# A fused two-layer block on one core: another order of the same work on the five engines

## The chip, the cores and the metric

The kernel runs on one core of one Trainium2 chip. The core has five engines that take instructions in order, each from its own stream: TensorE (PE; its weight loads are shown apart as PEld), VectorE (DVE), ScalarE (ACT), GpSimd (POOL) and SyncE (SP), which here issues all DMAs. The metric is the time of one execution on the device in microseconds (us), the median of the runs; lower is better.

## The reference

The input x has 8 sequences (batches) of 512 tokens of 256 channels. Four blocks follow each other, each as `x = x + layernorm(block(layernorm(x)))`:

- attention with 16 heads of 16 channels, keys and values from a 128-wide projection of the tokens, a rotary part of 32 channels that all heads share, and a causal softmax;
- a dense layer 256 to 1024 to 256, whose two weights are `w * scale` with `w` rounded to -1, 0 or 1 (ternary) and `scale` the mean absolute value of a row, with a low-rank term `gate * (x v^T b^T u^T)` added to the first product, and a squared relu between them;
- a mixer: a projection of the tokens, a short causal convolution, `cos` and `sin` of the result at 8 angles, running sums along the 512 tokens (`cumsum`) with decaying weights, products of the sums with the queries, a gate and an output projection;
- a dense layer 256 to 1024 to 256 with relu and biases.

## The kernel before

The work of each batch is cut into named items, each a few instructions on one engine or on several. Four chains hold them in the order in which each chain must run (`chains`, L145 to L153):

- `a`, the attention: token transposes (`xT`), projections (`ckv`, `q`, `k`, `v`), the scores in 40 tiles (`S0` to `S39`), their transposes (`T0` to `T39`), the products with the values (`PV`), the turning back (`OT`), and the output (`attnT`, `out`). A score tile is a product on PE (L948), a sum with a running minimum on DVE (L1439), an exponential on ACT (L1203), a transpose on PE (L956) and a copy out of PSUM on ACT (L1210) or DVE (L1378).
- `d`, both dense layers and the projections of the mixer. For the second dense layer of a batch: `oout` (the mixer's output projection on PE, L883), then statistics (`oystats`, `gstats` on ACT, L1146, with a power on POOL, L752), the sum with the residual (`osum` on DVE, L1359), the normalized tokens (`gnorm` on ACT, L1137), their transposes (`gxT` on PE, L865, and the copies on ACT, L1130), then `gc` (L873) and `gproj` (L883). `gystats` adds the bias on DVE (L1547) and takes statistics on ACT. `fc`, `fproj` are the same of the first dense layer; its `fproj` is a run of 64 products on PE (L883).
- `m`, the mixer: `turn` and `frac` bring the angles into one turn (L1261 on ACT in the first and the last batch, L1497 and L1507 on DVE), `fold`, `cos` and `sin` are ACT's waves (L1266, L1270, L1273; 8 of each in a batch), `scan` is DVE's running sum (L1516; 32 in a batch), `mix` the product with the queries (L1525), `gather` sums over partitions on PE (L1042; four in a batch), `gate` and `silu` (L1530, L1534) end it on DVE.
- `p`, what prepares the weights once: `ternary` (L1301 on ACT, L810 to L825 on POOL), 16 steps `prep` (products and transposes on PE with copies by ACT, L1313 to L1321, or DVE, L1573), `tables` and `means`.

`PARTS` says which items have instructions on which engine. `MERGE` holds a table per engine, written by hand or by a program: `a3 p a2` means three items of chain `a`, then one of `p`, then two of `a`. `merged` (L224) turns it into the engine's list of items, and each engine runs its list strictly in that order. The order between engines is kept by semaphores: each item waits for the semaphores of the items whose results or buffers it needs, whatever the tables say. So while batch b is in its attention, the dense layer and the mixer of batch b-1 and the last layer of batch b-2 run between its items.

`run` (L594) walks the list. It calls `prepare` for items of chain `p`, and before the first item that is of neither `a` nor `p` it calls `between`, which waits until all prepared weights are there: on PE and ACT for the loads, all `prep` steps, DVE's and POOL's steps, on DVE for the `prep` steps (L1105, L1324, L1603).

SP's list has the DMAs. Of the attention it has `pieces` (the queries and keys, cut into three bf16 parts, to memory), `fetch` (the next batch's tokens) and `group0` to `group3` (six DMAs each, L642, that bring the parts back in another layout; `S0`, `S10`, `S20` and `S30` wait for them). Of the mixer it has `kv`, `pw`, `rates`, `ratio`, `inv`. Each DMA waits in SP's stream for its data, and all later DMAs stand behind it. `group2` and `group3` wait for the score tiles 9 and 19 on PE; `pw4` to `pw7` wait for DVE's scans (the wait is at L294, in the helper `need`).

ACT holds one set of function tables. The exponential and the tanh are in one, the sine in another; the program's builder puts an ACT_TABLE_LOAD ahead of an activation whose function is not in the set held.

Of the kernel before, what the change touches and what calls it, by code (L numbers as in the profile page):

```python
# [14 lines left out]
B, T, D = 8, 512, 256  # L15
# [88 lines left out]
def head_items(b):  # L104
    return steps(b, [("fstats", 0), ("fstats", 1), ("fnorm", 0), ("fxT", 0), ("fnorm", 1), ("fxT", 1)]) if b < B else []
# [33 lines left out]
def steps(b, items):  # L139

    named = [(i, 0) if isinstance(i, str) else i for i in items]
    return [(b + i.endswith("+"), i.rstrip("+"), n) for i, n in named]


def chains():  # L145

    dense = head_items(0) + first_dense_items(0) + steps(0, [("late", n) for n in range(3)]) + head_items(1)
    for b in range(1, B):
        dense += first_dense_items(b) + second_dense_items(b - 1)
    return {"a": steps(0, ["stats", "centre", "norm", "xT"]) + sum((attention_items(b) for b in range(B)), []),  # L150
            "d": dense + second_dense_items(B - 1),
            "m": sum((mixer_items(b) for b in range(B)), []),
            "p": steps(0, [("ternary", n) for n in range(4)] + [("prep", n) for n in range(16)] + [("tables", n) for n in range(5)] + ["means"])}  # L153

PARTS = {
    "pe": "xT ckv q qr k kr v base S T PV OT attnT out fxT fc fproj zxT z total query gather oout gxT gc gproj prep",
    "act": "ystats fstats fystats zstats oystats gstats gystats centre norm xT q k v S T PV attnT fnorm fxT fc znorm zxT z weights query turn fold cos sin silu gnorm gxT gc gsum ternary prep",
    "dve": "stats ckv q qr k kr base S T OT sum fsum z weights ratio total rates turn frac scan mix gate silu "  # L160
           "osum gystats ternary prep tables means late",
    "pool": "stats q k ystats fstats fc fystats zstats oystats gstats gystats gsum ternary tables late",
    "sp": "fetch pieces group z kv ratio rates pw inv gsum",
}
# [1 line left out]

MERGE = {
# [12 lines left out]
    "act":  # L180
# [16 lines left out]
    "dve":  # L197
# [13 lines left out]
    "pool":  # L211
# [6 lines left out]
}  # L218


# [81 lines left out]
def sandwich_kernel(nc, x, w_kv_down, w_k_up, w_v_up, w_q, w_q_rope, w_k_rope, w_o, fast_b, w_fc, w_proj, u, v,  # L302
# [3 lines left out]
    with ExitStack() as ctx:  # L306
        def sb(name, shape):
            return ctx.enter_context(nc.sbuf_tensor(name, shape, F32))
# [74 lines left out]
        means = sb("means", [P, 4, TT])  # L383
# [24 lines left out]
        base = part(TT * (TT + 1) // 2 * P)  # L408
# [13 lines left out]
        ckv = part(T)  # L422
# [9 lines left out]
        total = zc[:, 0, 0:P]  # L432
# [8 lines left out]
        PV = 3  # L441
# [150 lines left out]
            return MH * (rep // RL * 2 * RL + half * RL + rep % RL + 1)  # L592

        def run(order, do, prepare, between):  # L594
            passed = False
            for chain, b, item, n in order:
                if chain == "p":
                    prepare(item, n)
                    continue
                if chain != "a" and not passed:  # L600
                    between()
                    passed = True
                do(b, item, n)

        def base_of(t):
            return base[:, t * (t + 1) // 2 * P:(t + 1) * (t + 2) // 2 * P]
# [15 lines left out]
        def _(sp):  # L622
# [59 lines left out]
            def do(b, item, n):  # L682
# [49 lines left out]
                if item == "gsum":  # L732
                    need(sp, g_sum, b, n + 1)
                    sp.dma_start(out[b, n * T // 2:(n + 1) * T // 2].rearrange("(t p) d -> p t d", p=P), x3[:, half_of(n)]
                                 ).then_inc(*stored.one)

            run(merged("sp"), do, lambda item, n: None, lambda: None)
            need(sp, stored, B - 1, 2)

# [958 lines left out]
```

## Time and profile before

| what | before |
|---|---|
| median of 3 runs | 1407.65 us (1405.14, 1407.65, 3031.54) |
| the profiled execution, from its first to its last instruction (span) | 1405.9 us |
| instructions in the profile | 23146 |
| PE, DVE, ACT, POOL busy in the span | 87%, 77%, 75%, 24% |
| mean granted clock of TensorE | 0.936 of 2.4 GHz |

The profile gives no own time for the profiled execution beside its span. The median of the runs is 1.75 us above the span, which stands for what lies around it. Busy shares are of the whole span; a busy PE is not one at its peak, since a product lasts twice as long at a granted clock of 1.2 GHz as at 2.4 GHz.

### The profile page before, as it was taken

The page shows a single profiled execution, that of the slowest core. Times are in us where ns is not written, and L with a number is a line of the kernel's source. Part 1 is how long each engine was busy: PE and PEld are TensorE (multiplying, and loading weights), DVE is VectorE, ACT ScalarE, POOL GpSimd, SP SyncE. Part 2 cuts the span into 40 slices and gives each one's busy share as a digit, 9 for nine tenths or more (in the row PEclk, how much of TensorE's full clock was granted, in tenths as well). Part 3 has the DMA queues.
Part 4 walks back from the last instruction along what each step waited for, and adds up shares of the span by engine and source line. Part 5 has one row for each costly group of instructions (what it writes and reads, how often), then busy time and mean ns, then how long its engine had stood idle before and what let it go on. Part 6 is the DMA issues. An engine that isn't in the chain of part 4 may idle for free.

```text
span 1405.9 us, 23146 instructions
## 1 busy us (share of the span) xinstructions
PE 1216.6 (87%) x8060; PEld 778.2 (55%) x8060; DVE 1089.1 (77%) x2259; ACT 1052.2 (75%) x2103; POOL 333.9 (24%) x317
## 2 busy tenths in 40 slices
PE   5889885999899988998799989999899988977347
PEld 2575653465556754675556755666566655534224
DVE  3683388788788979889788989898688988887830
ACT  4675788797959878797859888788949887458522
POOL 3944110520133102320124112310133110510101
PEclk9799996999999999999999999999999999998669
DMA  8504141514142123521333041523151140031100
GB/s 254 113 9 102 27 130 42 115 31 116 46 102 72 23 75 88 126 46 41 98 91 82 24 128 28 132 44 103 38 120 38 26 131 28 23 96 50 37 0 15
DMA packets 72084, 101.65 MB, mean 72 GB/s; under 512 B 10640, under 2 KB 44064, under 8 KB 71968
## 3 DMA queue, kind: packets, MB, share of 16 engines
q1 hardware_dynamic: 71968, 100.16, 27.3%
q8 instruction: 66, 1.08, 0.3%
q14 instruction: 50, 0.41, 0.1%
HBM read 74.44 MB, written 25.69 MB: 71 GB/s over the span
## 4 chain that ended last, share of the span: by engine, by line
PE 54%; DVE 16%; ACT 16%; issue 6%; POOL 5%; SPq 1%; DMA 1%; POOLq 0%; DVEq 0%; ACTq 0%
PE ps L873 19%; PE ps L883 15%; PE ps L956 5%; DVE work L1516 4%; ACT work L1203 4%; PE ps L1042 4%; DVE work L1439 3%; PE ps L974 3%; PE ps L948 3%; ACT work L1210 3%; DVE work L1507 2%; ACT xnd L1146 2%; DVE work L1525 2%; PE ps L865 1%; DVE work L1394 1%
## 5 line engine op out<-in xcount | busy, mean ns | idle before, releaser
L1516 DVE TENSOR_TENSOR_SCAN work<-work 128x512 f32<-128x512 f32 x256 | 313.1, 1255 | 39.5 <-ACT work L1270 37.8
L1203 ACT ACTIVATE work<-work 128x384 f32<-128x384 f32 (+3 forms) x512 | 264.4, 559 | 54.6 <-DVE work L1439 52.7
L1439 DVE CUSTOM_DVE_ANT_0 work<-ps,work 128x384 f32<-128x384 f32 (+3 forms) x512 | 228.0, 486 | 90.8 <-PE ps L948 87.0
L752 POOL TENSOR_TENSOR later_norms<-later_norms,singles 128x2 f32<-128x2 f32 x112 | 97.0, 867 | 768.9 <-ACT xnd L1146 465.4
L956 PE MATMUL ps<-ident,work 128*128 128x128 f32 x1280 | 203.4, 285 | 21.4 <-DVE work L1439 10.2
L956 PEld LDWEIGHTS ps<-ident,work 128*128 128x128 f32 x1280 | 151.8, 145 | 84.5 <-issue 35.3
L1210 ACT COPY work<-ps 128x512 f32<-128x512 f32 x300 | 169.9, 573 | 7.8 <-PE ps L956 7.3
L1525 DVE TENSOR_TENSOR work<-work 128x1024 f32<-128x1024 f32 x128 | 160.0, 1250 | 4.3
L948 PE MATMUL ps<-work 96*128 96x384 bf16 (+3 forms) x512 | 124.1, 310 | 38.7 <-ACT work L1210 32.1
L873 PE MATMUL ps<-led_xTd,wf 128*128 128x512 f32 x256 | 120.3, 621 | 3.9 <-issue 3.9
L873 PE MATMUL ps<-led_xTd,wfc 128*128 128x512 f32 x256 | 118.0, 596 | 0.0
L883 PE MATMUL ps<-wpr,hid 128*128 128x256 f32 x512 | 115.4, 385 | 2.5 <-POOL hid L772 2.5
L883 PE MATMUL ps<-wf,hid 128*128 128x256 f32 x512 | 114.8, 385 | 0.8 <-issue 0.8
L883 PEld LDWEIGHTS ps<-wf,hid 128*128 128x128 f32 x512 | 98.7, 194 | 15.9 <-issue 2.5
L883 PEld LDWEIGHTS ps<-wpr,hid 128*128 128x128 f32 x512 | 97.4, 193 | 17.2 <-POOL hid L772 3.6
L1507 DVE SCALAR_TENSOR_TENSOR work<-work,smalls 128x512 f32<-128x512 f32 x128 | 95.2, 785 | 6.4 <-ACT work L1261 4.8
L772 POOL TENSOR_TENSOR hid<-hid 128x512 f32<-128x512 f32 x64 | 79.8, 1259 | 84.6 <-ACT hid L1225 84.5
L1266 ACT ACTIVATE work<-work 128x1024 f32<-128x1024 f32 x64 | 67.1, 1055 | 40.3 <-DVE work L1507 40.1
L974 PE MATMUL ps<-work 128*32 128x128 f32 x2560 | 94.8, 288 | 0.0
L1042 PE MATMUL ps<-work,sel 128*32 128x512 f32 x512 | 67.2, 646 | 31.7 <-DVE work L1525 31.6
L948 PEld LDWEIGHTS ps<-work 96*128 96x128 bf16 x512 | 42.7, 99 | 93.2 <-ACT work L1210 43.1
L873 PEld LDWEIGHTS ps<-led_xTd,wf 128*128 128x128 f32 x256 | 49.4, 199 | 62.2 <-issue 62.1
(176 smaller groups left out, 1950.7 us busy)
## 6 DMA issues: line engine op xcount, KB each, us to landing
work<-values SPq DMA_DIRECT2D x64, 256.0 KB, 3.1
work<-ratios SPq DMA_DIRECT2D x64, 256.0 KB, 3.2
scratch<-work SPq DMA_DIRECT2D x32, 384.0 KB, 4.7
work<-scratch SPq DMA_DIRECT2D x64, 192.0 KB, 3.9
work<-scratch SPq DMA_DIRECT2D x64, 128.0 KB, 4.2
x_in<-x SPq DMA_DIRECT2D x8, 512.0 KB, 6.7
work<-scratch SPq DMA_DIRECT2D x64, 64.0 KB, 4.3
values<-work SPq DMA_DIRECT2D x16, 256.0 KB, 3.2
```

The costliest lines, as they stand in the source:

```text
L873: i = mm(dst, l, r, start=j == 0, stop=j == len(pairs) - 1)
L883: i = mm(ps[:, bank(b, name), t * D:(t + 1) * D], lhs[:, j, tt * P:(tt + 1) * P], rhs[:, j, :], start=j == 0, stop=j == n_k - 1)
L948: i = mm(out_of(b, name)[:, at:at + nk], stack[0:SROWS, hg % 2, 0, j, qt * P:(qt + 1) * P], stack[0:SROWS, hg % 2, 1, j, 0:nk], start=True ...
L956: i = tr(ps[:, bank(b, name), t * P:(t + 1) * P], sc[:, n % 4, t * P:(t + 1) * P], ident[:])
L974: i = mm(ps[32 * j:32 * j + 32, PV, qt * P:(qt + 1) * P], v_all[:, v0:v0 + 32], pt[:, (hg * UNITS + u) % 6, at + t * P:at + (t + 1) * P], ...
L1042: i = mm(ps[l * W:(l + 1) * W, bank(b, f"mem{quad}"), :], sel[:], ring[:, at, m, :], start=half == 0 and m == 0, stop=half == 1 and m == M ...
L1203: i = s_.activation(part_of, part_of, ACT.Exp, scale=-1.0, bias=nmax[:, row:row + 1])
L1210: s_.copy(pt[:, n % 6, 0:nk], out_of(b, name)[:, 0:nk]).then_inc(*drains(b, name))
L1439: i = v_.tensor_tensor_reduce(sc[:, n % 4, at:at + nk], out_of(b, name)[:, at:at + nk], base_of(qt), -SCORE_SCALE, BIG, ALU.add, ALU.min, ...
L1507: i = v_.scalar_tensor_tensor(ring[:, SIN_HALF[r], m, :], kvr[:, slot, :], turns[:, r, m:m + 1], whole[:, COS_HALF[r], m, :], ALU.mult, AL ...
L1516: v_.tensor_tensor_scan(ring[:, at, m, :], pwr[:, slot, :], ring[:, at, m, :], 0.0, ALU.mult, ALU.add).then_inc(*scanned.one)
L1525: v_.tensor_tensor(both, both, qc[:, half * MH:(half + 1) * MH], ALU.mult).then_inc(*mixed.one)
```

## The change

No instruction of the program text, no buffer and no semaphore wait of an item is changed. The tables of all five engines are replaced: of 1224 items of PE 178 stand elsewhere relative to the rest, of ACT's 1516 it is 357, of DVE's 1453 it is 339, of POOL's 244 it is 9, and of SP's 248 it is 60. The wait of `between` becomes an item `ready`, the last of chain `p`, with a place in the tables of PE, ACT and DVE. Cut to the lines that matter (of the tables the first lines, which have the preparation in them):

```diff
-            "p": steps(0, [("ternary", n) for n in range(4)] + [("prep", n) for n in range(16)] + [("tables", n) for n in range(5)] + ["means"])}
+            "p": steps(0, [("ternary", n) for n in range(4)] + [("prep", n) for n in range(16)] + [("tables", n) for n in range(5)] + ["means", "ready"])}
...
 MERGE = {
     "pe":
-        "a5 p a3 p a6 p4 a34 p a24 p a31 p3 a6 p a p a p a p a p a5 d a2 d a2 d a4 d6 a3 d a6 d a3 d a6 d a12 "
+        "a14 p6 a29 p a28 p a6 p a6 p2 a11 p a16 p a2 p a p2 a5 p d a2 d a d2 a3 d3 a2 d2 a3 d a5 d a4 d a2 "
...
     "act":
-        "a3 p a2 p a2 p4 a2 p6 a80 p a12 p2 a p2 a2 p a2 p a p d3 a3 d2 a d a2 d7 a3 d a6 d a3 d3 a6 d a3 d "
+        "a4 p a5 p7 a12 p a25 p a3 p a14 p a3 p a15 p a4 p a7 p a12 p a3 p4 d3 a3 d3 a3 d7 a3 d a5 d a2 d a2 "
...
     "dve":
-        "a p8 a34 p a21 p a21 p a9 p9 a7 p2 a2 p2 a p2 a3 m a24 d a4 d a19 d a2 d a4 d a2 d a2 d a4 d a2 d2 "
+        "a8 p3 a12 p3 a5 p2 a12 p2 a p a27 p2 a p a18 p6 a9 p3 a p2 a2 p a22 p a d a m a5 d a20 d2 a2 d a3 d "
...
     "sp":
-        "d a14 d2 m3 d m5 d2 m9 a7 d m4 d2 m3 d m6 a3 m a2 m3 d3 a2 d2 m d m6 d m6 a m a4 m3 d3 a2 d m4 d2 m4 "
+        "a2 d a11 d2 m3 d m2 d m2 a m9 a3 m a3 d2 a d2 m5 d m7 a5 d m4 a2 m d3 m2 d2 m d m6 a m a2 m2 a m d "
...
         def run(order, do, prepare, between):
-            passed = False
             for chain, b, item, n in order:
-                if chain == "p":
+                if item == "ready":
+                    between()
+                elif chain == "p":
                     prepare(item, n)
-                    continue
-                if chain != "a" and not passed:
-                    between()
-                    passed = True
-                do(b, item, n)
+                else:
+                    do(b, item, n)
```

Written out, the places of the tables that the prediction speaks of (batch b's attention is a*b*, and so on; items without an instruction on the engine are left out):

```
place                     before                                             after
ACT, start                ternary0 a0:q0 a0:q1                                a0:q0 ternary0 a0:q1
ACT, a0:S36 to a0:S37     S36 prep8 a1:centre S37                             S36 a1:centre S37 (prep8 stands ahead of a0:S27)
ACT, a1:S30 to a1:S37     S30 T27 S31 T28 turn2 S32 T29 S33 T30 turn3 ...     S30 T27 m0:fold0 d0:query3 S31 T28 S32 T29 S33 T30 ...
                          S36 T33 fold0 fold1 cos0 centre cos1 sin0 ...       S36 T33 fold1 cos0 cos1 centre sin0 ...
SP, group3 of a1          ahead of d0:z0                                      behind d0:z0, ratio0, kv0-3, pw0, rates0, pw1, pw2
SP, other groups          a3 0,1 behind m1:pw4; a4 0,1 behind m2:pw4;          a2 0 behind m0:pw7; a2 3 behind d1:z0; a4 1 behind m2:pw6;
                          a5 0,1 behind m3:pw5; a6 1 behind m4:pw6;           a5 1 behind m3:pw7; a6 0 behind m4:kv7, inv0;
                          a7 2,3 behind m5:pw7                                a7 1 behind m5:pw5; a7 3 behind m5:pw7
ACT, m1 last waves        cos6 cos7 sin6 sin7 a3:S19                          cos6 cos7 sin6 a3:S19 T16 sin7 d2:fystats0 a3:S20
ACT, m2 last waves        cos6 cos7 sin6 sin7 ... a4:S18                      cos6 cos7 sin6 a4:S17 T14 d3:fystats0 sin7 ... a4:S18
ACT, d2:gnorm0 to gnorm1  gnorm0 fold1 a5:norm ystats0 ystats1 gxT0 gnorm1    gnorm0 ystats0 gxT0 gnorm1 (a5:norm is ahead of gstats1)
PE, d3:oout to gxT0       oout S39 T36 T37 T38 gxT0                           oout T34 S38 T35 PV9 S39 T36 T37 gxT0
PE, d5:oout               PV11 oout OT3 attnT gxT0                            S39 oout T36 T37 T38 T39 PV10 PV11 OT3 attnT gxT0
DVE, a7:S39               S39 m5:silu turn0 frac0 turn1 frac1 of m6           silu, turn0, frac0, turn1 stand ahead of S39
DVE, m7 middle            gystats0 of d6 after frac5, gystats1 after scan15   both after mix7, ahead of gate0
PE, ready and between     ahead of d0:fxT0                                    the same
DVE, ready and between    behind a0:sum1, ahead of a1:ckv                     behind a1:S5, ahead of a1:T2 and d0:fsum0
ACT, ready and between    behind prep15, ahead of d0:fstats0                  the same
```

## Rows read from the trace of the kernel before

**Rows 1.** Windows: us, each engine's busy time (instructions), PEclk, DMA share, GB/s

```profile
0.00:102.00 102.00, 77.13 (x685) 51.52 (x686) 63.40 (x224) 64.51 (x141) 64.56 (x57) 0.90 0.49 130
...
300.00:1142.00 842.00, 787.96 (x5552) 507.79 (x5551) 722.30 (x1539) 690.75 (x1398) 175.28 (x168) 0.97 0.29 75
1142.00:1350.00 208.00, 146.15 (x615) 85.80 (x613) 173.10 (x194) 125.89 (x226) 36.66 (x32) 0.84 0.15 46
```

**Rows 2.** The waits of TensorE: in total, times, longest

```profile
PE ps L865 <- ACT xnd L1137: 38.7, 13, 7.4
```

**Rows 3.** Timeline, all engines: start us, us, what, instructions, idle before

```profile
18.29 4.77 PE L873 MATMUL ps<-xTa,wq 128*128 128x512 f32 x8
...
20.07 0.42 ACT L1301 ACTIVATE wpr<-work 128x256 f32<-128x256 f32 x1 [5.47 <-DMA work<-v]
...
23.28 1.04 ACT L1189 CAST work<-ps 128x512 bf16<-128x512 f32 x2
...
24.72 0.61 POOL L761 CAST work<-xna 128x512 bf16<-128x512 f32 x1 [0.27 <-DVE xna L1385]
```

**Rows 4.** The timeline of ACT, end of the first batch's scores

```profile
91.17 0.58 ACT L1318 COPY wfc<-ps 128x512 f32<-128x512 f32 x1 [2.38 <-PE ps L1095]
```

**Rows 5.** The timeline of ACT, second batch's scores and the first waves

```profile
204.90 1.33 ACT L1261 ACTIVATE work<-work,smalls 128x512 int32<-128x512 f32 x2
...
214.11 2.00 ACT L1266 ACTIVATE work<-work 128x1024 f32<-128x1024 f32 x2
```

**Rows 6.** The timeline of TensorE, the same stretch

```profile
201.46 0.38 PE L948 MATMUL ps<-work 96*128 96x512 bf16 x1 [1.33 <-ACT work L1210]
...
231.71 0.61 PE L948 MATMUL ps<-work 96*128 96x256 bf16 x2 [11.67 <-ACT work L1210]
```

**Rows 7.** The timeline of SP, the first batch's rates

```profile
195.32 1.98 SPq L717 DMA_DIRECT2D rates<-work  x4
```

**Rows 8.** Line 642, the group loads: ns of one issue; landing

```profile
L642 SPq DMA_DIRECT2D work<-scratch x192: 302/421/1749, 38.0 to 1103.7; - x192
...
DMA to landing us min/median/max: 2.9/4.2/6.3
```

**Rows 9.** ACT's lines, loads ahead of a cosine: count, busy, mean, idle

```profile
L1270 ACT ACT_TABLE_LOAD x15 | 19.2, 1283 | 0.3
```

**Rows 10.** The timeline of ACT at the last waves of the second batch's mixer

```profile
466.15 1.99 ACT L1273 ACTIVATE work<-work 128x1024 f32<-128x1024 f32 x2
468.16 1.28 ACT L1203 ACT_TABLE_LOAD   x1
469.45 0.91 ACT L1203 ACTIVATE work<-work 128x256 f32<-128x256 f32 x2
```

**Rows 11.** The timeline of TensorE, the same place

```profile
464.14 6.21 PE L883 MATMUL ps<-wpr,hid 128*128 128x256 f32 x28
```

**Rows 12.** The timeline of TensorE, three of the waits of rows 2

```profile
695.44 1.12 PE L865 MATMUL ps<-ident,xnd 128*128 128x128 f32 x4 [4.91 <-ACT xnd L1137]
...
837.67 1.11 PE L865 MATMUL ps<-ident,xnd 128*128 128x128 f32 x4 [2.05 <-ACT xnd L1137]
...
1157.09 1.12 PE L865 MATMUL ps<-ident,xnd 128*128 128x128 f32 x4 [4.53 <-ACT xnd L1137]
```

**Rows 13.** The lines of DVE: count, busy, mean ns, idle before

```profile
L1507 DVE SCALAR_TENSOR_TENSOR work<-work,smalls 128x512 f32<-128x512 f32 x128 | 95.2, 785 | 6.4 <-ACT work L1261 4.8 <-DVE x L1359 0.2
L1497 DVE TENSOR_SCALAR work<-work,smalls 128x512 int32<-128x512 f32 x96 | 46.7, 528 | 6.0 <-DMA work<-values 3.2 <-PE ps L1042 1.5 <-DVE x L1359 1.2
...
L1547 DVE TENSOR_TENSOR xnd<-ps,b2r 128x512 f32<-128x512 f32 x16 | 11.0, 686 | 46.5 <-PE ps L883 46.5
...
L1534 DVE SCALAR_TENSOR_TENSOR work<-work 128x1024 f32<-128x1024 f32 x8 | 9.8, 1221 | 2.5 <-ACT work L1277 2.5
```

**Rows 14.** The timeline of DVE, the middle of the last batch's mixer

```profile
1313.14 0.69 DVE L1530 TENSOR_TENSOR work<-ps,work 128x512 f32<-128x512 f32 x1 [3.10 <-PE ps L1042]
```

**Rows 15.** The waits of SP's queue: in total, times, longest

```profile
SPq L294 <- DVE work L1516: 207.4, 27, 22.5
```

More of the change, by code:

```diff
@@ L152, in chains @@
             "m": sum((mixer_items(b) for b in range(B)), []),
-            "p": steps(0, [("ternary", n) for n in range(4)] + [("prep", n) for n in range(16)] + [("tables", n) for n in range(5)] + ["means"])}
+            "p": steps(0, [("ternary", n) for n in range(4)] + [("prep", n) for n in range(16)] + [("tables", n) for n in range(5)] + ["means", "ready"])}
 PARTS = {
-    "pe": "xT ckv q qr k kr v base S T PV OT attnT out fxT fc fproj zxT z total query gather oout gxT gc gproj prep",
-    "act": "ystats fstats fystats zstats oystats gstats gystats centre norm xT q k v S T PV attnT fnorm fxT fc znorm zxT z weights query turn fold cos sin silu gnorm gxT gc gsum ternary prep",
+    "pe": "xT ckv q qr k kr v base S T PV OT attnT out fxT fc fproj zxT z total query gather oout gxT gc gproj prep ready",
+    "act": "ystats fstats fystats zstats oystats gstats gystats centre norm xT q k v S T PV attnT fnorm fxT fc znorm zxT z weights query turn fold cos sin silu gnorm gxT gc gsum ternary prep ready",
     "dve": "stats ckv q qr k kr base S T OT sum fsum z weights ratio total rates turn frac scan mix gate silu "
-           "osum gystats ternary prep tables means late",
+           "osum gystats ternary prep tables means late ready",
     "pool": "stats q k ystats fstats fc fystats zstats oystats gstats gystats gsum ternary tables late",
```

81 rows, old and new, of the table MERGE are left out of this document.

## The prediction

> **What bounds the kernel now.** I read the windows by stage first, then the waits of each engine, then the timelines at the longest waits; the chain that ended last is cut into nearly two thousand short pieces by the interleaving and names no single stage. The reader is to see three regimes in the windows [rows 1]. In the first 102 us no engine is busy for more than 77.13: the weights are prepared, the first attention runs alone, and one engine waits for the next. From 300 to 1142 TensorE is the bound: it is busy for 788 of 842 us, DVE for 722 and ACT for 691; its idle time is 54 us in all. From 1142 to 1350 no attention is left to fill in, and DVE is the busiest with 173.1 of 208; TensorE has 146.15, and its granted clock falls to 0.84. So an order can give back at most the 54 us of the middle with what its stalls cost in clock (0.97 of full speed means 842 x 0.03 x 2 = 51 us at 1.2 GHz, about 25 us lost), the 35 us in which DVE idles behind it, and part of the start. The waits that an order can cure are of one kind: TensorE at the transposes behind a layernorm, 38.7 us in 13 times, the longest single sort [rows 2].
>
> The change moves many items by little. Ahead of the last score tile of every batch TensorE has the same items in both tables, but for four preparation steps in the first batch and one `gxT` in batch 6; on ACT and DVE at most four items differ. So the stages stand where they stood, and I price the places where the two tables part at a wait that the trace shows.
>
> **Part by part,** as a change of the profiled execution (span 1405.9).
>
> The item `ready` costs nothing. On PE and ACT its place is that of the old wait. On DVE it moves some twenty items back, but there the first item behind the old wait, `ckv` of the second batch, needs a product that PE issues only after the last preparation step in both tables. Bounds: 0 either way.
>
> The start: ACT held the first copies of the queries behind the sixteen absolute sums of `ternary0` (20.07 to 23.28), and now does the first one ahead of them. That query product is half of a run of 4.77 us from 18.29, so it is there at 20.7; the copy takes half of 1.04; the sums start at 21.2 in place of 20.07 and end at 24.4, 1.15 later. POOL stands behind these sums with all its pieces; it had 0.27 of waiting for DVE ahead of its first piece at 24.72, so it loses 0.9 [rows 3]. The pieces, their round trip through memory and the first score tile follow: **+0.9**.
>
> End of the first batch's scores: ACT waited 2.38 us at 91.17 for preparation step 8, ahead of the centring and `S37` [rows 4]. The step now stands far earlier on both engines, where ACT waits for PE again, with slack behind it. Bounds 0 and -2.4; half: **-1.2**.
>
> The second batch: TensorE idles 11.67 us ahead of `S39` while ACT runs the first waves of the mixer [rows 6]. Of ACT's items between `S30` and `S37` two `turn` of 1.33 leave; one copy (0.58 by the like of it [rows 4]) joins, and the `fold` that comes out of the wave (1.0 [rows 5]) stays in this stretch: -2.1. Against it, SP now issues this batch's `group3` behind `rates0` and two `pw`. The rates were issued at 195.32, in 1.98 [rows 7]; two more issues and six of a group at 0.42, and a landing of 4.2 [rows 8], make 204.9, where `S30` started at 201.46 [rows 6]: up to 3.4 late. Bounds -2.1 and +1.3; I take **0**, since the two terms are of one size.
>
> ACT's table loads: the program text is the same, but a load goes wherever the function's set changes in ACT's order. The trace has 15 ahead of a cosine [rows 9], and counting the changes in the old table gives the trace's number for each line. In the new one the last waves of batches 1 and 2 are cut by a score tile: a change to the exponential and one back, twice, so 4 loads more. Each is 1.283 us: 5.1 in all on ACT. While they run TensorE has the run of 64 products of `fproj` before it: 28 of them took 6.21 [rows 11], 64 take 14.2. If that cover is gone, all 5.1 shows; bounds 0 and +5.1. One of four: **+1.3**. On the price of a load: the sine ends at 468.14, the load runs from 468.16 to 469.44 and the exponential starts at 469.45 [rows 10], so 1.28 is all that it costs here. The Trainium skill (ScalarE: Activation LUTs, "What ACT_TABLE_LOAD costs") adds a drain of about 1.38 us to the 1.283 of the load for every change of set, 2.66 together; by it the four would be 10.6, one of four +2.7, and the sum 1.4 higher. No such drain stands in the rows, so the sum goes without it.
>
> The waits behind layernorms [rows 12]: in batch 2's last layer (4.91) one `fold` of 1.0 and some statistics of the next tokens leave ACT between the two `gnorm`: bounds 0 and -4.9, taken -1.0. In batch 3's (2.05) a product with the values and a score tile more stand between `oout` and `gxT`: bounds 0 and -2.05, half, -1.0. In batch 5's (4.53) `oout` moves ahead of the last four transposes and two products with the values: the wait can go whole, but it lies in the stretch where DVE is the bound; bounds 0 and -4.5, half, -2.2. Together **-4.2**. What is late next is the same statistics on ACT, a little earlier. Where a stall goes, the slow clock behind it goes too: 25 us lost beside 54 idle is 0.46 for each us, **-1.9**.
>
> The tail: ahead of the last score tile of the last batch DVE now has `silu` (1.221), two `turn` (each two of 0.528) and one `frac` (two of 0.785) that stood behind it [rows 13]: 1.2 + 2.1 + 1.6 = 4.9 us less in the stretch that DVE bounds. DVE idles 120 of 842 us in the stretch ahead, some 7 in 50, so there is room for them. Bounds 0 and -4.9; DVE is busy for 83% of the tail [rows 1]: **-4.1**. In the middle of the last mixer DVE waits 3.10 us at `gate` for PE [rows 14]; the two bias additions of 0.686 [rows 13] that stood ahead now stand in that wait: **-1.4**, bounds 0 and -1.4.
>
> Sum: 0.9 - 1.2 + 0 + 1.3 - 4.2 - 1.9 - 4.1 - 1.4 = -10.6, so a span of 1395.3. The median of the runs was 1.75 above the span: **1397 us**, 0.8% less. All lower ends together (-2.4, -2.1, -11.5 for the waits with -5.3 of clock, -6.3 for the tail, +0.9) make 1381, all upper ends (0.9, 1.3, 5.1) 1415.
>
> **The rivals.** One: the table cures much more than I can pair. A third of the middle's 54 us idle and 25 of clock, and of DVE's 35 in the tail, is 38 us: 1370. For it: waits of this kind are spread over all batches, and 339 to 357 items of DVE and ACT move. Against: the same items stand ahead of each batch's end, and the moves that I could pair go both ways. Chance 0.18.
>
> Two: the forecast's gains are taken up on the way. The loads show whole (+3.8), the tail does not profit (+5.5), the slow clock stays (+1.9): 1408. For it: the old order had covered most waits, and DVE's idle time is the sort that moves from one place to the next. Chance 0.27.
>
> Three, on the other side: SP. Its stream is strict, and the new table sets eight group loads behind mixer DMAs that wait for DVE's scans or sums. Such a wait took 207.4 us in 27 times, 7.7 each [rows 15]. When a group lands after PE's turn (for the first at 201.46), PE, DVE and ACT all stand, since the scores feed the three. Late by 7.7 in four of the eight, that is +31: 1428. It decides where the scan is not done 7 us (six issues and a landing) ahead of the tile. For it: the first of them is late by my own working. Against: the old table had such places too, and the groups of the other batches stand some ten tiles ahead of their use. Chance 0.10.
>
> **How the numbers follow.** The forecast has 0.45, and its own range is 1381 to 1405. What tells from no change for this kernel is about 2%, 28 us: 1379.5 and 1435.8 are the bounds. Faster is the first rival, 0.18. Slower is the third with its worse half and what I do not see, 0.09; the rest of it ends within 2%. Same is 0.73. The range goes from 1374, half way into the first rival, to 1424, most of the way to the third.
>
> **What would show it.** Right: the first `S0` later by about 1 us; 37 table loads on ACT; no wait of 2.4 at preparation step 8; the `gxT` wait of batch 5 gone and batch 2's down by 1 or more; the last score tile to the end shorter by 5. Wrong: `group3` of the second batch landing before 201, loads that stop PE, or a window from 300 to 1142 whose TensorE idle differs from 54 by more than 15 either way; that last would mean that the unpaired moves, not these places, made the time.

## The result and the profile after

The changed kernel took 1456.24 us (median of 4 runs) against 1406.45 of the kernel before on the same chip: 1.0359 times as long, 95% interval 1.0335 to 1.0382. One of the runs of before, of 3031.54 us, is in the median and not in this ratio. The forecast was 1397 with a range of 1374 to 1424, so the sign was wrong. The profiled execution has a span of 1456.1 us, 50.2 more, with the same work: PE has the same 8060 instructions, and ACT has 2107 in place of 2103, four table loads more.

The windows of the profile after, in the stages of [rows 1]:

```profile
0.00:102.00 102.00, 75.97 (x632) 48.77 (x636) 62.26 (x218) 64.47 (x140) 64.55 (x57) 0.90 0.49 130
300.00:1142.00 842.00, 761.91 (x5135) 483.86 (x5134) 676.71 (x1433) 661.98 (x1316) 173.03 (x165) 0.96 0.28 70
```

In the middle TensorE idles 842 - 761.9 = 80 us where it idled 54, and gets through 5135 products in place of 5552. The prediction named that window as the place that would show its reading wrong, from a difference of 15 on.

To find the place I took from both traces the moments at which each batch's first score tile starts and its last one ends on PE, and call what lies between a score stretch. Its lengths in us, with those of four experiments that follow:

| | start to a0 | a0 | a1 | a2 | a3 | a4 | a5 | a6 | a7 | a1 to a7 | between, in all | tail, to PE's last |
|---|---|---|---|---|---|---|---|---|---|---|---|---|
| before | 45.2 | 45.5 | 93.1 | 92.1 | 88.9 | 89.2 | 90.1 | 96.3 | 89.8 | 639.6 | 411.9 | 256.2 |
| after | 47.0 | 49.8 | 95.0 | 99.1 | 97.5 | 92.9 | 94.2 | 103.4 | 93.6 | 675.7 | 428.8 | 247.2 |
| e3 | 45.9 | 49.8 | 94.4 | 91.2 | 89.4 | 89.2 | 89.1 | 97.9 | 88.5 | 639.6 | 422.3 | 255.3 |
| e13 | 44.7 | 46.1 | 95.0 | 99.6 | 97.4 | 94.0 | 94.7 | 101.2 | 92.6 | 674.5 | 419.4 | 255.9 |
| e5 | 47.0 | 49.9 | 93.7 | 108.5 | 103.9 | 102.2 | 104.3 | 115.5 | 99.6 | 727.6 | 423.5 | 249.8 |
| e9 | 46.9 | 49.8 | 97.9 | 101.1 | 95.7 | 97.1 | 93.7 | 103.5 | 92.8 | 681.8 | 427.0 | 252.0 |

After against before: +1.8 to the first tile, +4.3 in the first batch's scores, +36.1 in the other seven stretches, +16.9 between them, -9.0 in the tail: +50.1. No stretch stands out; all seven are longer, by 2 to 9.

What a stretch loses is seen in its windows. The columns are those of [rows 1]; batches 3 and 6, then the sum over the seven. Before:

```profile
422.50:511.50 89.00, 83.09 (x699) 56.26 (x698) 79.17 (x193) 80.98 (x162) 17.11 (x17) 1.00 0.16 37
...
897.20:993.50 96.30, 89.45 (x705) 58.91 (x705) 86.58 (x218) 81.71 (x173) 15.91 (x17) 0.96 0.23 63
...
sum 639.70, PE 580.58 PEld 385.52 DVE 548.95 ACT 559.78 POOL 113.91; mean PE 82.94 PEld 55.07 DVE 78.42 ACT 79.97 POOL 16.27
```

After:

```profile
440.80:538.30 97.50, 87.29 (x698) 57.61 (x698) 76.21 (x195) 82.14 (x163) 19.80 (x17) 0.96 0.16 40
...
944.30:1047.70 103.40, 93.00 (x708) 61.02 (x709) 80.71 (x208) 82.99 (x175) 16.44 (x17) 0.93 0.25 68
...
sum 675.70, PE 591.89 PEld 386.51 DVE 535.22 ACT 558.68 POOL 112.29; mean PE 84.56 PEld 55.22 DVE 76.46 ACT 79.81 POOL 16.04
```

TensorE's instruction counts in the seven windows are nearly those of before (4744 in all in place of 4756). TensorE idles 83.8 us in place of 59.1, +24.7, and is busy 11.3 longer with these few products less. Part of the second is the clock: by the traces' records of the granted clock, TensorE is busy at 1.2 GHz for 37.1 us of the seven stretches in place of 23.1, and half of these 14.0 us, 7.0, is the most that this can cost. The other 4 us are not explained. How the clock comes in is seen in this piece of batch 3's stretch. Windows after:

```profile
510.00:518.30 8.30, 5.40 (x60) 3.67 (x60) 7.80 (x24) 5.55 (x13) 0.00 (x0) 0.98 0.00 0
518.30:526.40 8.10, 7.94 (x62) 4.22 (x62) 3.13 (x7) 6.84 (x15) 0.70 (x1) 0.60 0.01 2
526.40:534.50 8.10, 7.31 (x72) 4.58 (x69) 5.50 (x27) 6.17 (x13) 0.03 (x1) 1.00 0.01 3
```

And TensorE's timeline there:

```profile
515.65 0.60 PE L953 MATMUL ps<-ident,work 128*128 128x128 f32 x4
516.94 0.39 PE L945 MATMUL ps<-work 96*128 96x512 bf16 x1 [0.69 <-ACT work L1207]
518.35 1.11 PE L953 MATMUL ps<-ident,work 128*128 128x128 f32 x4 [1.01 <-DVE work L1436]
...
526.66 0.61 PE L953 MATMUL ps<-ident,work 128*128 128x128 f32 x4
```

In the first window PE is busy for 5.40 of 8.30 us; in the second its mean clock is 0.60 of 2.4 GHz, so most of it ran at 1.2, and the four transposes of a tile take 1.11 where they took 0.60. DVE is busy there for only 3.13 of 8.10 us.

The waits have no single author. The waits of TensorE and one of DVE, over the whole execution before, in total, times, longest:

```profile
PE ps L948 <- ACT work L1210: 32.1, 35, 11.7
...
PE ps L956 <- DVE work L1439: 10.2, 17, 1.9
PE ps L956 <- ACT work L1210: 9.6, 16, 1.8
...
DVE work L1439 <- PE ps L948: 87.0, 72, 11.7
```

After (the line of [rows 2] is the second):

```profile
PE ps L945 <- ACT work L1207: 41.0, 54, 11.0
PE ps L862 <- ACT xnd L1134: 34.2, 18, 5.6
...
PE ps L953 <- DVE work L1436: 15.0, 27, 2.2
PE ps L953 <- ACT work L1207: 12.4, 14, 2.3
...
PE ps L945 <- DMA work<-scratch: 6.3, 3, 4.2
...
DVE work L1436 <- PE ps L945: 120.5, 113, 11.0
```

In the program a score tile and a transpose each need a free PSUM bank. The score tile gets it when ACT has copied an earlier transposed tile out (L945), the transpose when DVE or ACT has passed over the tile that held it (L953). These three lines are 51.9 us in 68 times before and 68.4 in 95 after: more waits, each of about 0.7 us. They grow by 16.5, two thirds of the 24.7; the rest is spread over small lines. They are the ring in which the tiles go round the three engines, and it is closed: DVE's wait for score products goes from 87.0 us in 72 times to 120.5 in 113.

### The profile page after: what moved, and what is told of

Same layout as the page of the kernel before. It is cut to its first block, busy times and chain, and to the rows that moved or that the text cites. A ratio compares the mean times of both kernels' runs of the same rounds, so it can differ in the third digit from the quotient of the medians.

```text
span 1456.1 us, 23147 instructions
## 1 busy us (share of the span) xinstructions
PE 1237.0 (85%) x8060; PEld 780.2 (54%) x8060; DVE 1085.4 (75%) x2259; ACT 1058.5 (73%) x2107; POOL 333.2 (23%) x317
## 4 chain that ended last, share of the span: by engine, by line
PE 51%; ACT 18%; DVE 17%; issue 8%; POOL 3%; DMA 2%; SPq 1%; DVEq 0%; POOLq 0%; ACTq 0%
PE ps L870 16%; PE ps L880 14%; DVE work L1513 5%; PE ps L953 5%; DVE work L1436 4%; PE ps L971 4%; PE ps L1039 4%; PE ps L945 3%; ACT work L1200 3%; ACT work L1207 3%; ACT xnd L1143 3%; PE ps L862 2%; DVE work L1522 1%; ACT xnd L1134 1%; DMA work<-scratch 1%
## 5 line engine op out<-in xcount | busy, mean ns | idle before, releaser
L1513 DVE TENSOR_TENSOR_SCAN work<-work 128x512 f32<-128x512 f32 x256 | 309.0, 1238 | 23.3 <-ACT work L1267 19.4
L1436 DVE CUSTOM_DVE_ANT_0 work<-ps,work 128x384 f32<-128x384 f32 (+3 forms) x512 | 230.2, 486 | 122.7 <-PE ps L945 120.5
L953 PE MATMUL ps<-ident,work 128*128 128x128 f32 x1280 | 206.5, 288 | 30.4 <-DVE work L1436 15.0
L953 PEld LDWEIGHTS ps<-ident,work 128*128 128x128 f32 x1280 | 153.9, 147 | 94.8 <-DVE work L1436 33.9
L945 PE MATMUL ps<-work 96*128 96x384 bf16 (+3 forms) x512 | 126.1, 313 | 49.0 <-ACT work L1207 41.0
L880 PEld LDWEIGHTS ps<-wpr,hid 128*128 128x128 f32 x512 | 97.4, 192 | 19.2 <-POOL hid L769 5.4
L945 PEld LDWEIGHTS ps<-work 96*128 96x128 bf16 x512 | 42.8, 100 | 103.7 <-ACT work L1207 54.8
L870 PEld LDWEIGHTS ps<-led_xTd,wf 128*128 128x128 f32 x256 | 49.8, 201 | 65.9 <-issue 61.2
```

Source lines behind the costliest of these rows:

```text
L870: i = mm(dst, l, r, start=j == 0, stop=j == len(pairs) - 1)
L880: i = mm(ps[:, bank(b, name), t * D:(t + 1) * D], lhs[:, j, tt * P:(tt + 1) * P], rhs[:, j, :], start=j == 0, stop=j == n_k - 1)
L945: i = mm(out_of(b, name)[:, at:at + nk], stack[0:SROWS, hg % 2, 0, j, qt * P:(qt + 1) * P], stack[0:SROWS, hg % 2, 1, j, 0:nk], start=True ...
L953: i = tr(ps[:, bank(b, name), t * P:(t + 1) * P], sc[:, n % 4, t * P:(t + 1) * P], ident[:])
L1436: i = v_.tensor_tensor_reduce(sc[:, n % 4, at:at + nk], out_of(b, name)[:, at:at + nk], base_of(qt), -SCORE_SCALE, BIG, ALU.add, ALU.min, ...
L1513: v_.tensor_tensor_scan(ring[:, at, m, :], pwr[:, slot, :], ring[:, at, m, :], 0.0, ALU.mult, ALU.add).then_inc(*scanned.one)
```

## The experiments

The tables count items by chain; the diffs below write a piece of them out as items, without those that have no instruction on the engine. Where two orders are joined, each engine takes the items that it had begun in the first order's trace at the named moment, and then what is left in the second order. Each time stands beside runs of the kernel before on the same chip (medians 1403.6 to 1406.1).

### The item, SP and the table loads: nothing that can be told

```diff
-                if chain != "a" and not passed:
-                    between()
...
+                if item == "ready":
+                    between()
```

> The order of before on all five engines, with the wait for prepared weights as an item put where the old code made it. Theory (the loss of 50 us lies in the order of PE, ACT and DVE inside the score stretches): 1406, within 3. Rival (the wait as an item costs something by itself): over 1410.

Measured: 1405.99, 0.9994 (0.9977 to 1.0012). The wait as an item, at the old place, is free, as forecast.

SP in e2, one of its places (POOL's table is that of before too):

```diff
+a1:group3
 d0:z0 d0:ratio0 m0:kv0 m0:kv1 m0:kv2 d0:z1 m0:kv3 m0:pw0
-d0:rates0
 m0:pw1 m0:pw2
-a1:group3
 m0:pw3
+d0:rates0
```

> The changed order on PE, ACT and DVE; SP and POOL keep the order of before. Theory: SP and POOL have little to do with it, 1456 within 5. Rival (the group loads behind the mixer's transfers on SP make the score stretches late): most of the 50 us comes back, under 1430.

Measured: 1456.72, 1.0377 (1.0339 to 1.0414): nothing comes back. In the changed kernel PE waited for group loads 6.3 us in 3 times, 4.22 of them ahead of batch 6; in e2 this is 0.8, and the time is the same within its interval, which is 5 us either way. What SP and POOL cost together is no more than that.

ACT in e7, one of the two places:

```diff
 m1:cos6 m1:cos7 m1:sin6
+m1:sin7
 a3:S19 a3:T16
-m1:sin7
 d2:fystats0 a3:S20
```

> The changed order, with two sines moved back next to the sine before them on ACT (the last of mixer batch 1 and of mixer batch 2), so that four ACT table loads of 1.28 us go, 37 to 33. Theory (loads stand in ACT's waits for DVE): 1453 to 1457. Rival (each load is paid in full and delays the score tiles behind it): 1451 or less; all of 4 x 1.28 would be 1451.1, and more if the stretches of batches 3 and 4 lose their whole excess of 8.6 and 3.7.

Measured: 1457.28, 1.0353 (1.0323 to 1.0383), with 33 loads. The four loads cost nothing that can be told: the interval is 4 us either way, and the two stretches that lost their loads are no shorter in the trace of e7 (97.6 and 94.5 against 97.5 and 92.9). ACT's timeline of the changed kernel at one cut wave:

```profile
488.10 1.04 ACT L1270 ACTIVATE work<-work 128x1024 f32<-128x1024 f32 x1
489.15 1.28 ACT L1200 ACT_TABLE_LOAD   x1
490.45 0.91 ACT L1200 ACTIVATE work<-work 128x256 f32<-128x256 f32 x2
491.26 0.56 ACT L1207 COPY work<-ps 128x512 f32<-128x512 f32 x1
491.84 1.28 ACT L1270 ACT_TABLE_LOAD   x1
```

And TensorE's beside it:

```profile
486.17 7.07 PE L880 MATMUL ps<-wpr,hid 128*128 128x256 f32 x32
493.08 0.38 PE L945 MATMUL ps<-work 96*128 96x512 bf16 x1
493.30 7.07 PE L880 MATMUL ps<-wpr,hid 128*128 128x256 f32 x32
```

The loads lie under `fproj`, as the prediction had it; there is no gap on PE.

### The order inside the score stretches: the loss

e3 on DVE, the beginning of batch 3's stretch, against the changed order:

```diff
 a3:S0
-m1:scan13 m1:mix6 m1:scan14 d0:gystats1 a3:S1 a3:S2 a3:S3 m1:scan15 m1:mix7 a3:S4
+a3:S1 a3:S2 m1:scan13 m1:mix6 m1:scan14 m1:scan15 a3:S3 a3:S4 d0:gystats1 m1:mix7
```

> For batches 1 to 7 the work between the first and the last score tile goes in the order of before, everything else in the changed order; SP keeps the order of before. In the trace after the change the score stretches of batches 1 to 7 are longer by 1.9, 7.0, 8.6, 3.7, 4.1, 7.1 and 3.8 us, 36 in all. Theory (the interleaving inside these stretches is the cost): about 36 of the 50 come back, 1420, between 1412 and 1428. Rival (the loss is spread, each stretch hands on what the one before left late): 1435 to 1450.

Measured: 1421.35, 1.0110 (1.0080 to 1.0140). The seven stretches are back at 639.6, each within 2 of before. That the tenth agrees is chance: other runs with the old order there (e1, e4, e8) have 637.5 to 638.1. The windows of e3, batches 3 and 6 and the sum:

```profile
431.90:521.20 89.30, 82.95 (x698) 56.31 (x698) 77.98 (x196) 79.23 (x161) 16.51 (x17) 1.00 0.15 36
...
912.50:1010.40 97.90, 88.76 (x708) 57.98 (x709) 87.35 (x221) 85.38 (x181) 18.11 (x19) 0.98 0.25 68
...
sum 639.50, PE 575.61 PEld 381.41 DVE 544.20 ACT 556.47 POOL 113.17; mean PE 82.23 PEld 54.49 DVE 77.74 ACT 79.50 POOL 16.17
```

What is left of the loss is the first batch's 4.3 and 10.4 between the stretches; the tail keeps only 0.9 of its 9.0 (255.3 against 256.2 before). The converse, e13, is the order of before with that edit turned round:

> The converse of e3: the order of before everywhere, except that between the first and the last score tile of batches 1 to 7 the work goes in the changed order; SP keeps the order of before. Theory (the order inside the stretches is by itself enough for the 36 us): 1436 to 1446. Rival (it costs only together with the changed order between the stretches, from which work arrives in another state): 1406 to 1420. Rival (as with the dense or the mixer items alone, two orders mixed at all cost more than either): over 1456.

Measured: 1451.09, 1.0337 (1.0313 to 1.0360): above the range that I gave, by what the changes of order add between the stretches (+7.5) and since the tail's gain is not in it. The stretches themselves are those of the changed kernel, 674.5 against 675.7. So the old order there gives the 36 us back, and the new order there is by itself enough to lose them.

### Which items: neither chain alone

e5 on PE:

```diff
 a3:S0
-d0:gproj1 a3:S1 a3:S2 d2:fc0 a3:S3 d2:fc1 a3:T0 a3:S4 a3:T1 a3:S5 m1:gather1 a3:T2
+a3:S1 a3:S2 d0:gproj1 a3:S3 a3:T0 a3:S4 d2:fc0 a3:T1 a3:S5 m1:gather1 a3:T2 d2:fc1
```

> The changed order, but inside the score stretches of batches 1 to 7 the dense items take the places among the attention items that before gave them, on PE, ACT and DVE; the mixer items keep the changed places; SP keeps the order of before. Theory (the dense items do it: blocks of 7 us on PE right behind one score tile, sums on DVE that wait for POOL's statistics ahead of ready score tiles): 25 or more of the 36 us come back, 1425 to 1432. Rival (the mixer's scans, mixes and sines do it): over 1450. Rival (neither alone, the two must fit together): about 1440.

e6 on DVE:

```diff
 a3:S0
-m1:scan13 m1:mix6 m1:scan14 d0:gystats1 a3:S1 a3:S2 a3:S3 m1:scan15 m1:mix7 a3:S4
+d0:gystats1 a3:S1 a3:S2 m1:scan13 m1:mix6 m1:scan14 m1:scan15 a3:S3 a3:S4 m1:mix7
```

> The counterpart: inside the score stretches of batches 1, 3, 4, 6 and 7 the mixer items take the places of before, the dense items keep the changed ones. In these five stretches 24.6 us were lost. Theory (dense items): 1450 to 1457. Rival (mixer items): about 1432. Rival (the two must fit together): worse than or like the changed kernel, 1450 to 1470.

Measured: e5 1506.23, 1.0702 (1.0677 to 1.0728); e6 1503.52, 1.0688 (1.0659 to 1.0717). My theory of the dense items fell, and so did that of the mixer items: each edit alone costs some 50 us more (e6 in five stretches only), and the old places of both, as in e3, give 36 back. Both times lie above every range that I gave. TensorE's waits in e5:

```profile
PE ps L944 <- ACT work L1206: 60.8, 56, 10.5
...
PE ps L952 <- DVE work L1435: 24.3, 30, 3.2
PE ps L952 <- ACT work L1206: 22.0, 21, 2.7
```

107.1 us in the three lines, where the changed kernel has 68.4. So places of the dense items from one order and of the mixer items from the other do not go together. Since each mixture brings a loss of its own, e5 and e6 do not tell which kind of item had cost the 36.

### Sensible repairs: worse

In the trace before, 6 score tiles of batches 1 to 7 stood ready while DVE began a mixer or dense item directly ahead of them; after, 49. I took this for the cause. e9 on DVE, one of the 49:

```diff
 a3:S10 m1:scan17
-m1:mix8
 a3:S11
+m1:mix8
 a3:S12
```

> The changed order on four engines; on DVE alone, inside the score stretches of batches 1 to 7, a score tile goes ahead of the mixer or dense items directly before it that started after the tile's product was done in the trace after the change: 49 tiles pass 69 items (34 of them scans and mixes). In the trace before, the same rule finds 6 tiles. Theory (score tiles that stand ready behind a scan, mix or sum on DVE make TensorE wait a ring later): 10 to 25 us come back, 1431 to 1446. Rival (that is a symptom of TensorE's own lateness): 1452 or more.

e10 on ACT:

```diff
 a3:S7 a3:T4
-d2:fc0
 a3:S8
-d2:fc1 d2:fc2
 a3:T5
+d2:fc0 d2:fc1 d2:fc2
 a3:S9
```

> As e9, except that on DVE only mixer items are passed (33 tiles pass 45 items), and that on ACT 77 score tiles or their copies pass 120 dense items in the same way (no item that would split a group of sines from its table). Theory (DVE's part is what counts, ACT's waits are waits for DVE): within 5 of e9. Rival (ACT's dense items delay the ring as much): 8 or more below e9.

Measured: e9 1463.80, 1.0416 (1.0388 to 1.0445), 7 above the changed kernel; e10 1477.70, 1.0516 (1.0492 to 1.0541). That theory fell too. TensorE's waits in e9:

```profile
PE ps L943 <- ACT work L1205: 44.2, 59, 10.5
...
PE ps L951 <- ACT work L1205: 12.2, 13, 2.8
PE ps L951 <- DVE work L1434: 12.0, 23, 1.7
```

The sum of the three is 68.4 us in 95 times, the very same as before the repair: a transpose waits 3.0 us less for DVE, a score tile 3.2 more for its bank. The repair did what it was meant to: from the end of a tile's products on PE to its start on DVE there are, added up over batches 1 to 7, 181 us after the change, 117 before it and 116 in e9. Yet the stretches are 6.1 us longer than in the changed kernel and the tail is 4.8 longer (252.0 against 247.2). So ready tiles behind other work on DVE were a sign of the misfit, not its cause. What e9 pays for instead is not shown; that the items that were passed come late is a guess. e10 differs from e9 on DVE as well as on ACT, so its further 14 us, which neither of my guesses allowed for, belong to no single engine.

e11 measures the price of a misfit in the order of before, on DVE:

```diff
-a3:S12
 m1:scan16
+a3:S12
 m1:scan17 a3:S13
-a3:S14
 m1:mix8
+a3:S14
```

> The order of before; on DVE alone the 68 score tiles of batches 1 to 7 that have a scan or a mix directly behind them go behind that one item, of 1.25 us each. Theory (TensorE, DVE and ACT pass score tiles round with little in hand, so a late tile on DVE is paid on TensorE): 15 to 40 us lost of the 85 that the tiles are later, 1421 to 1446. Rival (there is slack for one item): 1410 or less.

Measured: 1420.57, 1.0109 (1.0067 to 1.0152): 15.3 us lost, at the low end. Of 85 us by which 68 tiles are set back, 18% reaches the end; most of such a shift is taken up. The 15.3 that are left are about a third of what the change lost.

### The head and the tail

e8 on ACT, at the start:

```diff
 a0:xT0
+a0:q0
 p0:ternary0
-a0:q0
 a0:q1
```

> The changed order on PE, ACT, DVE and POOL until the first score tile of batch 1, then the order of before; SP keeps the order of before. That tile starts 7 us later in the trace after. Theory (what the head loses stays lost, since TensorE is the bound behind it): 1411 to 1414. Rival (the later stretches take it up): 1405 to 1408.

Measured: 1409.70, 1.0032 (1.0017 to 1.0047), 3.7 us more and below my range: the first score tile of batch 1 was 7 us later in the trace after, and about 4 of these stay. The interval, 2.4 to 6.6 us, leaves open how much of the 7 is taken up behind.

e4 on PE:

```diff
 a7:PV9 a7:S39
+d5:oout0
 a7:T36 a7:T37 a7:T38 a7:T39 a7:PV10 a7:PV11
-d5:oout0
 a7:OT3
```

> The order of before until the last score tile of batch 7 starts, then the changed order on PE, ACT, DVE and POOL. From that tile to the end before took 264 us and after 255. Theory (the tail's gain is its own): 1397 to 1402. Rival (the gain was made of work that the slower stretches ahead had already done): 1404 to 1408.

e12, on DVE:

```diff
 a7:S20
-m5:scan26
+m5:mix13 m5:scan28
 a7:S21 a7:S22
```

> The order of before until score tile 20 of batch 7 starts, then the changed order on PE, ACT, DVE and POOL. From that tile to the end the trace after took 9 us less than the trace before, and here the mixer work that the change puts ahead of the last score tile is inside, which e4 left out. Theory (that work is what shortens the tail): 1396 to 1399, 3 or more below e4. Rival (e4's 4 us were all that the new tail has): 1401 to 1403.

Measured: e4 1401.71, 0.9979 (0.9965 to 0.9993); e12 1404.67, 1.0011 (0.9996 to 1.0026). e4 is the best order of the study, below both kernels by a little. e12's premise was wrong: since DVE is behind PE, e4 has `silu`, `turn0`, `frac0` and `turn1` ahead of `a7:S39` too. e12 has a shorter tail (249.6 against 251.5 in e4), but the change of order in the middle of batch 7's stretch makes that stretch 94.8 in place of 89.8.

## Why the prediction was wrong

The step that failed is in the prediction's second paragraph: "the stages stand where they stood, and I price the places where the two tables part at a wait that the trace shows". That the same items stand ahead of each batch's end is true, but for the few that it names. It does not follow that the stage in between takes as long. Of the 874 moves on PE, ACT and DVE (some 95 of them of items without an instruction on that engine) I priced some twenty; the others meet no wait in the trace before, were costed at nothing, and made waits of their own: +36.1 in the stretches, +16.9 between them. e3 and e13 show the first; e5 and e6 show that the dense and the mixer items of the two orders cannot be exchanged one kind at a time. The prediction had read the tightness itself, TensorE 94% busy in the middle with 54 us of idle, and used it only as a bound on the gain. It bounds the gain alone: a stretch in which three engines hand tiles round, with TensorE idle for 9% of it before (59.1 of 639.7 us), had little to win and much to lose.

Four of the five signs that the prediction gave for being right came true, or nearly so: the first `S0` 1.8 us later, 37 table loads, the `gxT` waits, the shorter tail. The time still went the other way. Such signs test the places that were priced, and not the sum. The sign of being wrong that it gave, TensorE's idle time in the middle, was the one that told.

Point by point:

- `ready`: 0 forecast, 0 measured at the old place (e1). Its new place on DVE was not tried alone.
- The start, +0.9: POOL's first piece at 25.87 in place of 24.72 [rows 3], +1.15, and the first score tile +1.8. Right, if small. The first batch's scores were costed at -1.2, since the wait of 2.38 at preparation step 8 [rows 4] should go. It is at 82.19 now, 1.95 long, and the stretch is 4.3 longer in place of 1.2 shorter; in all the head costs 3.7 (e8).
- The second batch, 0: `rates0` is issued at 201.94 and `group3` behind it at 205.19 to 208.10, as the working said, 7 late by the stretches ahead. `S30` waits 1.07 for it, and the stretch is 1.9 longer.
- Table loads, +1.3: 37, each 1.283, hidden under `fproj`; e7 puts them at 0, within 4. The drain that the Trainium skill adds (ScalarE: Activation LUTs, "What ACT_TABLE_LOAD costs") is not in these rows either: 0.01 us lie on either side of a load.
- The waits behind layernorms, -4.2: the three of [rows 12] went from 4.91 to 1.52, from 2.05 to 0.69, and to nothing, though another of 1.52 came. The timeline of TensorE after:

```profile
724.07 0.66 PE L862 MATMUL ps<-ident,xnd 128*128 128x128 f32 x4 [1.52 <-ACT xnd L1134]
726.25 1.11 PE L862 MATMUL ps<-ident,xnd 128*128 128x128 f32 x4 [1.52 <-ACT xnd L1134]
...
878.37 1.11 PE L862 MATMUL ps<-ident,xnd 128*128 128x128 f32 x4 [0.69 <-ACT xnd L1134]
```

  Net 7.8 less at these places, yet the whole line went only from 38.7 to 34.2 us, in 18 times in place of 13 [rows 2]: what is cured where one looks comes back where one does not.
- The clock, -1.9: the sign was wrong, since the waits grew. 0.46 us for each us of wait, times 24.7, is 11.4, and TensorE is busy 11.3 longer in the stretches; but that the two agree is luck. At most 7.0 of the 11.3 is the clock, and in e3 TensorE idles 63.9 us, 4.8 more than before, and is busy 5.0 less.
- The tail, -5.5: 9.0 shorter in the trace after, behind a stretch of batch 7 that is 3.8 longer, so 5.2 for both together. With the order of before ahead of it the tail is 4.7 shorter in e4 (4.0 of its median), but only 0.9 in the trace of e3, which has the same order there: one trace tells the tail to some 4 us. DVE's wait at `gate` is 0.92 in place of 3.10 [rows 14]. About right in size; which of the two moves brings it is not shown.
- Rival three, SP: e2 rules it out, to within 5 us. The change as a whole was slower than that rival's 1428, by a mechanism that none of the three named.

What stays open is which moves inside the stretches cost, and how much each. Giving one kind of item its old places does not mend it (e5, e6), and the one simple reading of the trace failed (e9, e10). The 16.9 between the stretches were not taken apart: 10.4 of them are there in e3 and 7.5 in e13. One engine's old order beside the new one of the others was not tried: PE, ACT and DVE wait for each other tile by tile, and two orders might close these waits to a circle. That a planner with other durations drew the second table is a guess that no run here tests.

## What to carry to other kernels

Where several engines run strict lists that were drawn up together, a list drawn anew is a new schedule, and not the old one with a few places mended: price it by what the tight stages can lose, and, as this one case goes, give "slower" a large share where the bound engine is already above 90% busy. Pairing moves with visible waits finds mostly gains, because the waits that the moves make are not in the trace. And do not exchange one kind of item for another order's places: both such mixtures were worse here than either whole (e5, e6). Two orders joined at moments in time need not be (e3, e4, e13).

## What the hardware showed unexpectedly

Four table loads of 1.283 us among the score tiles, 5.1 us of ACT, changed the time by nothing that can be told (e7), while 49 tiles that went ahead of 69 items on DVE, without any work added, cost 7 us (e9). And a wait of 4.22 us on TensorE for a group load ahead of a stretch could be taken away without an effect on the end that the runs can tell from their 5 us either way (e2).
